# A three-layer Macaron kernel: ternary weight pieces scaled and clamped one step apart, down's passes moved, and the x1 loads queued ahead of the weight reloads

### Which function is being tuned?

```python
# x: (8, 4096, 1024); D = 1024, INNER = 4096
def _weight_quant(w):
    scale = 1.0 / jnp.clip(jnp.mean(jnp.abs(w)), 1e-05)
    return jnp.clip(jnp.round(w * scale), -1.0, 1.0) / scale
def _act_quant(x):
    scale = 127.0 / jnp.clip(jnp.max(jnp.abs(x), axis=-1, keepdims=True), 1e-05)
    return jnp.clip(jnp.round(x * scale), -128.0, 127.0) / scale
def _bitlinear(x, w):
    return jnp.einsum('bsi,oi->bso', _act_quant(x), _weight_quant(w))
def ffn(x):
    return _bitlinear(silu(_bitlinear(x, w_gate)) * _bitlinear(x, w_up), w_down)

x = x + 0.5 * ffn(_layernorm(x))
x = x + attn(_layernorm(x))   # four D x D projections, three cumulative sums over time
x = x + 0.5 * ffn(_layernorm(x))
```

### What does the change do?

The scaling and the clamp of a ternary piece become two functions, and the calls are placed so that a piece is scaled one step before it is clamped. The scaling goes in most cases to ScalarE; both are called in the middle of a step, behind the gate product, where they stood at its beginning.

```diff
-    def tern(dst, src, view, m, on_act, tok, clear):
+    def tern_scale(src, m, on_act, tok):
         whole = src.bitcast(I32)
         if on_act:
             S.need(tok, t_mean[m])
-            t = S.did(se.activation(out=whole, in_=src, func=AF.Copy, scale=rsc[m]))
+            return S.did(se.activation(out=whole, in_=src, func=AF.Copy, scale=rsc[m]))
...
+    def tern_clamp(dst, src, view, t, clear):
         V.need(t, clear)
-        return V.did(ve.tensor_scalar(out=dst, in0=view(whole), scalar1=-1.0, scalar2=1.0,
+        return V.did(ve.tensor_scalar(out=dst, in0=view(src.bitcast(I32)), scalar1=-1.0, scalar2=1.0,
                                       op0=ALU.max, op1=ALU.min, saturate=False))
...
+        if c == 0 and k == 1:
+            if p + 3 < 16 and p + 3 < 10:
+                piece_scale(1, p + 3, up_slot[p + 3], up_tok[p + 3], True)
+            elif p + 2 < 16 and p + 2 >= 10:
+                piece_scale(1, p + 2, up_slot[p + 2], up_tok[p + 2], False)
+            if p + 2 < 16:
+                up_clamp(p + 2)
```

```diff
-        d_late = [0] * 8 + [4] * 8
+        d_late = [0] * 8 + [4, 4, 2, 6, 4, 4, 4, 4]
-        prep_at = [0, 1, 0, 0, 1, 1, 1, 3, 2, 1, 1, 1, 1, 1, 2, 1]
+        prep_usual = [0, 1, 0, 0, 1, 1, 1, 3, 2, 1, 1, 1, 1, 1, 2, 1]
+        prep_late = [0] * 11 + [2, 4, 4, 4, 3]
...
-    abs_at = {7: [0], 8: [1], 9: [2], 10: [4], 11: [3, 5], 12: [6], 13: [7], 14: [8], 15: [9]}
-    load_at = {4: [0], 5: [1], 6: [2], 7: [4], 8: [5], 9: [3, 6], 10: [8, 9], 11: [7, 10], 12: [11], 13: [12, 13],
-               14: [14], 15: [15]}
+    abs_at = {8: [0], 9: [1], 10: [2], 12: [3, 4], 13: [5], 14: [6, 7], 15: [8, 13], 16: [12, 14], 17: [9, 15],
+              18: [10, 11]}
+    load_at = {4: [0], 5: [1], 6: [2], 8: [3, 4], 9: [5], 10: [6, 7], 11: [13], 12: [12, 8, 14], 13: [9, 15],
+               14: [11, 10]}
...
+    kept_at = {3: [3, 1], 4: [0, 2], 5: [4]}
+    tiles_at = {5: [12, 13], 6: [14, 15, 10], 7: [11, 16, 17], 8: [18, 19, 20], 9: [21, 22, 23]}
...
+            if p == 11 and k == 0:
+                for n in range(24, 32):
+                    tile_scale(n, False)
+                    tile_clamp(n)
```

```diff
             pj = project(c, dc)
-            if c == NA - 1 and dc in (3, 7):
-                h0 = 0 if dc == 3 else D
-                t_load(0 + dc // 4, ("g", dc // 4), WG, h0, h0 + D, PE.now(), t_store[0])
-                t_load(2 + dc // 4, ("u", dc // 4), WU, h0, h0 + D, PE.now(), t_store[1])
-                if dc == 7:
-                    t_load(4, ("g", 2), WG, 2 * D, 4 * D, PE.now(), t_store[0])
+            pj_end = PE.now()
         un = None
         if units and s >= units[0][2]:
             un = units.pop(0)
             if un[1] % 2 == 0:
                 resid2(un[0], un[1] // 2)
             tw = out_proj(un[0], un[1], 7)
+        if c == NA - 1 and dc in (3, 7):
+            if dc == 7:
+                resid2(c, 0)
+            h0 = 0 if dc == 3 else D
+            t_load(0 + dc // 4, ("g", dc // 4), WG, h0, h0 + D, pj_end, t_store[0])
+            t_load(2 + dc // 4, ("u", dc // 4), WU, h0, h0 + D, pj_end, t_store[1])
...
+    resid2(NA - 1, 1)
+    t_load(4, ("g", 2), WG, 2 * D, 4 * D, pj_end, t_store[0])
```

More of the change, by code:

```diff
@@ L150, in build_nc @@
     tq = [at(f"tq{i}", [128, 2, CT], I32, o + i * 2048) for i in range(2)]
-    abs_scr2 = at("absscr2", [128, 2048], BF16, o)
     o += 4096
@@ L161, in build_nc @@
     o += 2048
+    abs_scr2 = at("absscr2", [128, 2048], FP8, o - 2048)
     aq = [at(f"aq{i}", [128, 8, CT], BF16, o + i * 4096) for i in range(2)]
@@ L321, in abs_piece @@
         t = S.did(se.activation(out=slots[k][:, :] if scr is None else scr[:, :], in_=slots[k][:, :],
-                                func=AF.Abs, accum_out=asum[m][:, j:j + 1]))
+                                func=AF.Abs, accum_out=asum[m][:, j:j + 1], saturate=False))
         if scr is None:
@@ L352, in tern @@
             S.need(tok, t_mean[m])
-            t = S.did(se.activation(out=whole, in_=src, func=AF.Copy, scale=rsc[m]))
-        else:
-            V.need(tok, t_mean[m])
-            t = V.did(ve.tensor_scalar(out=whole, in0=src, scalar1=rsc[m], scalar2=None, op0=ALU.mult))
+            return S.did(se.activation(out=whole, in_=src, func=AF.Copy, scale=rsc[m]))
+        V.need(tok, t_mean[m])
+        return V.did(ve.tensor_scalar(out=whole, in0=src, scalar1=rsc[m], scalar2=None, op0=ALU.mult))
+    def tern_clamp(dst, src, view, t, clear):
         V.need(t, clear)
-        return V.did(ve.tensor_scalar(out=dst, in0=view(whole), scalar1=-1.0, scalar2=1.0,
+        return V.did(ve.tensor_scalar(out=dst, in0=view(src.bitcast(I32)), scalar1=-1.0, scalar2=1.0,
                                       op0=ALU.max, op1=ALU.min, saturate=False))
@@ L370, in build_nc, with piece_scale, piece_clamp, tern_piece @@
     half_tok = {}
-    def tern_piece(m, j, k, tok):
-        t = tern(piece_dst(m, j), slots[k][:, :], lambda ap: shaped(ap, m), m, (False, j % 3 != 0, True)[m], tok,
-                 over(m, j))
+    def piece_scale(m, j, k, tok, on_act):
+        slot_tok[k] = tern_scale(slots[k][:, :], m, on_act, tok)
+    def piece_clamp(m, j, k):
+        t = tern_clamp(piece_dst(m, j), slots[k][:, :], lambda ap: shaped(ap, m), slot_tok[k], over(m, j))
         slot_tok[k] = t
         t_tern[m, j] = [t]
+    def tern_piece(m, j, k, tok):
+        piece_scale(m, j, k, tok, False)
+        piece_clamp(m, j, k)
     d_xr = [sem("d_xr0"), sem("d_xr1")]
@@ L581, in quant_scale @@
             sl = ring(c, j)
-            V.need(s2_tok[c], tq_free[j % 2], abs_free[0])
+            V.need(s2_tok[c], tq_free[j % 2])
             t = V.did(ve.tensor_tensor(out=tq[j % 2][:, :, :], in0=hs[sl][:, :, :],
@@ L668, in ffn_phase @@
             d_at = d_late if late else d_usual
+            prep_at = prep_late if late else prep_usual
             for p in range(NP):
-                extra(c, p, False)
+                extra(c, p, 0)
                 if c > 0 and p == (11 if late else 4):
@@ L691, in ffn_phase @@
                     tsl, b = gate_mul(c, p, tg, k)
+                extra(c, p, 1)
                 if prev is not None:
@@ L715, in ffn_phase @@
                     next(pg, None)
-                extra(c, p, True)
+                extra(c, p, 2)
             for _ in pg:
@@ L732, in build_nc @@
         abs_piece(0, j, j, gate_tok[j], abs_scr)
-        if j > 0:
+        for _ in range((0, 0, 0, 0, 2, 2, 2, 2, 2, 2, 2, 1, 0, 0, 0, 0)[j]):
             next(pg0)
     t_mean[0] = mean_of(0)
-    up_slot = {6: 8, 7: 9, 8: 10, 0: 11, 4: 12, 9: 13, 10: 14, 11: 15, 1: 4, 2: 5, 3: 6, 5: 7}
+    up_slot = {6: 8, 7: 9, 8: 10, 0: 11, 4: 12, 9: 13, 11: 14, 10: 15, 1: 4, 2: 5, 3: 6, 5: 7}
     up_tok = {}
@@ L756, in build_nc, with up_clamp @@
     t_store = []
-    def up_tern(j):
+    def up_clamp(j):
         k = up_slot[j]
-        tern_piece(1, j, k, up_tok[j])
+        piece_clamp(1, j, k)
         if j in (1, 2, 3, 5):
@@ L764, in up_tern @@
             up_tok[n] = load_piece(1, n, k)
-    up_tern(0)
-    up_tern(1)
+    piece_scale(1, 0, up_slot[0], up_tok[0], False)
+    piece_scale(1, 1, up_slot[1], up_tok[1], True)
+    up_clamp(0)
+    up_clamp(1)
+    piece_scale(1, 2, up_slot[2], up_tok[2], True)
     for _ in pg0:
         pass
-    dn_order = list(range(6, 16)) + list(range(6))
-    dn_slot = dict(zip(dn_order, [8, 9, 10, 15, 8, 9, 10, 15, 8, 4, 9, 10, 15, 5, 6, 7]))
+    dn_order = list(range(5, 16)) + list(range(5))
+    dn_slot = dict(zip(dn_order, [8, 9, 10, 15, 8, 9, 10, 4, 8, 9, 4, 10, 15, 5, 6, 7]))
     dn_tok = {}
@@ L777, in dn_load, with dn_abs @@
         dn_tok[j] = load_piece(2, j, dn_slot[j])
-    def dn_abs(i, scr):
+    def dn_abs(i):
         j = dn_order[i]
-        abs_piece(2, j, dn_slot[j], dn_tok[j], scr)
-    abs_at = {7: [0], 8: [1], 9: [2], 10: [4], 11: [3, 5], 12: [6], 13: [7], 14: [8], 15: [9]}
-    load_at = {4: [0], 5: [1], 6: [2], 7: [4], 8: [5], 9: [3, 6], 10: [8, 9], 11: [7, 10], 12: [11], 13: [12, 13],
-               14: [14], 15: [15]}
+        if i < 11:
+            abs_piece(2, j, dn_slot[j], dn_tok[j], None)
+        else:
+            abs_free[0] = qx_free[0]
+            abs_piece(2, j, dn_slot[j], dn_tok[j], abs_scr2)
+            qx_free[0] = abs_free[0]
+    abs_at = {8: [0], 9: [1], 10: [2], 12: [3, 4], 13: [5], 14: [6, 7], 15: [8, 13], 16: [12, 14], 17: [9, 15],
+              18: [10, 11]}
+    load_at = {4: [0], 5: [1], 6: [2], 8: [3, 4], 9: [5], 10: [6, 7], 11: [13], 12: [12, 8, 14], 13: [9, 15],
+               14: [11, 10]}
     def stage_free(sl):
@@ L789, in stage_free @@
         return [t for t in (slot_tok[k], half_tok.get((k, 0)), half_tok.get((k, 1))) if t is not None]
-    half = {}
-    for k, off in ((15, O_XR), (10, O_H + 2 * 8192), (7, O_WD + 3 * 8192)):
+    half = {(16, 0): xp[0], (16, 1): xp[1]}
+    for k, off in ((15, O_XR), (10, O_H + 2 * 8192), (6, O_WD + 2 * 8192), (7, O_WD + 3 * 8192)):
         for i in range(2):
```

(72 more changed lines are left out.)

### What does the profiler show before the change?

How to read it: one execution, slowest core, us unless ns; L and a number is a source line. 1 busy time by engine, 2 the same in 40 slices (tenths; PEclk the granted TensorE clock), 3 DMA queues, 4 the chain that set the end, 5 groups by cost and what they waited for, 6 DMA issues and landing times.

```text
span 3659.5 us, 58738 instructions; the slowest of 8 cores (3635.2 to 3659.5 us)
## 1 busy us (share of the span) xinstructions
PE 3293.3 (90%) x23558; PEld 2301.9 (63%) x23558; DVE 2489.8 (68%) x4638; ACT 1770.5 (48%) x2460; POOL 257.1 (7%) x466
## 2 busy tenths in 40 slices
PE   0367999999999999987989875999999999999998
PEld 0254777777777777743434433777777777777775
DVE  3557666677777776649999984766666666666664
ACT  4575444444444444438888862444444444444442
POOL 0000000000000000004444431000000000000000
PEclk9978999999999999999999997999999999999999
DMA  7753320011110001351222223310111010111000
GB/s 223 233 175 133 127 81 36 35 41 55 39 35 36 36 35 36 73 124 41 81 104 81 93 81 104 110 35 36 37 40 35 36 36 35 36 53 47 36 24 35
DMA packets 82174, 253.36 MB, mean 69 GB/s; under 512 B 9201, under 2 KB 13297, under 8 KB 81394
## 3 DMA queue, kind: packets, MB, share of 16 engines
q1 hardware_dynamic: 74336, 240.15, 19.1%
q0 software_dynamic: 4160, 8.39, 1.5%
q10 hardware_dynamic: 3410, 1.07, 0.1%
HBM read 195.05 MB, written 62.91 MB: 70 GB/s over the span
## 4 chain that ended last, share of the span: by engine, by line
PE 74%; DVE 12%; ACT 7%; DMA 2%; SPq 2%; issue 2%; POOL 0%; DVEq 0%; POOLq 0%; ACTq 0%
PE ps L616 24%; PE ps L497 22%; PE ps L489 21%; PE ps L949 4%; SPq L116 2%; PE ps L1072 2%; DVE kv L994 1%; DVE hring L524 1%; DMA xrb<-x1s 1%; ACT L965 1%; PE ps L437 1%; ACT L1007 1%; DVE xr L628 1%; ACT stg L353 1%; DVE kk L1041 1%
## 5 line engine op out<-in xcount | busy, mean ns | idle before, releaser
L489 PE MATMUL ps<-aq,wg 128*128 128x256 bf16 x8192 | 998.6, 276 | 51.5 <-DVE wu L358 29.3
L497 PE MATMUL ps<-aq,wu 128*128 128x256 bf16 x8192 | 983.2, 273 | 8.3 <-DVE hring L524 8.3
L616 PE MATMUL ps<-wd,hring 128*128 128x512 fp8e4 x4096 | 953.9, 381 | 21.8 <-ACT hring L593 10.6
L489 PEld LDWEIGHTS ps<-aq,wg 128*128 128x128 fp8e4 x8192 | 806.6, 99 | 222.9 <-issue 59.6
L497 PEld LDWEIGHTS ps<-aq,wu 128*128 128x128 fp8e4 x8192 | 803.5, 98 | 108.8 <-issue 12.5
L518 ACT ACTIVATE pp<-pp 128x512 f32<-128x512 f32 x512 | 322.0, 629 | 960.9 <-DVE pp L511 959.4
L511 DVE TENSOR_TENSOR pp<-ps,cgb 128x512 f32<-128x512 f32 x512 | 352.3, 688 | 609.6 <-PE ps L489 607.8
L616 PEld LDWEIGHTS ps<-wd,hring 128*128 128x128 bf16 x4096 | 401.4, 98 | 425.6 <-issue 29.5
L528 ACT ACTIVATE pp<-hring 128x512 f32<-128x512 f32 x512 | 322.4, 630 | 282.1 <-DVE hring L524 282.1
L524 DVE TENSOR_TENSOR hring<-ps,pp 128x512 f32<-128x512 f32 x512 | 352.3, 688 | 155.4 <-PE ps L497 118.1
L593 ACT CAST hring<-tq 128x512 bf16<-128x512 int32 x512 | 311.9, 618 | 162.0 <-DVE tq L583 162.0
(11 more groups left out here) (133 smaller groups left out, 2532.6 us busy)
## 6 DMA issues: line engine op xcount, KB each, us to landing
stg<-wut SPq DMA_DIRECT2D x20, 1024.0 KB, 12.8
stg<-wgt SPq DMA_DIRECT2D x16, 1024.0 KB, 19.3
stg<-wdt SPq DMA_DIRECT2D x16, 1024.0 KB, 5.9
xr<-x SPq DMA_DIRECT2D x32, 512.0 KB, 6.7
x1s<-xr SPq DMA_DIRECT2D x32, 512.0 KB, 2.8
xt<-x1s SPq DMA_DIRECT2D x32, 512.0 KB, 6.4
xrb<-x1s SPq DMA_DIRECT2D x32, 512.0 KB, 4.0
x2s<-xrb SPq DMA_DIRECT2D x32, 512.0 KB, 2.9
```

Source lines behind the costliest of these rows:

```text
L489: last = te.matmul(out=ps[:, g_bank[k], t2 * CT:(t2 + 1) * CT], lhsT=WG[:, ic, i0:i0 + 128], rhs=aq[c % 2][:, ic, :], start=(ic == 0), sto ...
L497: last = te.matmul(out=ps[:, u_bank[k], t2 * CT:(t2 + 1) * CT], lhsT=WU[:, ic, i0:i0 + 128], rhs=aq[c % 2][:, ic, :], start=(ic == 0), sto ...
L616: last = te.matmul(out=bank(4 + hf), lhsT=hq[sl][:, i2, t2 * 128:(t2 + 1) * 128], rhs=WD[:, 2 * pr + i2, hf * 512:(hf + 1) * 512], start=( ...
```

### How fast was the old version?

| | us |
|---|---|
| median of 3 runs (lowest to highest) | 3664.54 (3659.07 to 3708.47) |
| the profiled execution's own time | 3660.68 |
| its span on the slowest core, which the rows are from | 3659.5 |
| TensorE busy | 3293.3 (90%) |
| VectorE busy | 2489.8 (68%) |
| ScalarE busy | 1770.5 (48%) |

### Faster or slower?

New time over old: 0.9873, so faster.

The changed kernel takes 3619.35 us (median of 4 runs, 3607.11 to 3809.86), the kernel before 3661.81 us (median of 4, 3654.26 to 3708.47). The ratio is 0.9873, with a 95% interval of 0.9825 to 0.9922: about 42 us by the medians, inside the range of 3580 to 3640 us, but 13 us above the 3606 us that were forecast.

The account below looks back on a forecast made before the run. The prediction took TensorE to bound the kernel except at the start and the end of attention, where it waits. From 3664 us it took off 38 and 20 for 3606 us, 8 times in 10 between 3580 and 3640.

Parts of the forecast that it names:

- Chunk 0: Start, chunk 0: scaled a step ahead, held by the sum of VectorE's work, 70 to 80 us instead of 97; gain 20 us.
- Chunk 1 up to the last clamp: Chunk 1, steps 3 to 11: 58 us of VectorE work where they last 78; another 20 us, together about 38.
- The burst of eight tiles: Chunk 1, step 11: VectorE turns eight tiles alone, about 12 us while TensorE waits, already part of the 20 us.
- The gain at the last clamp carried whole to chunk 2: From last down clamp to chunk 2: the sum took off the start's full 38 us, with no loss behind the clamp.
- the packing: Behind step 11: the burst and the preparation packed behind it stall chunk 2; named only as a risk for the other side.
- The first step where it was: Start: TensorE's first step stood at 149 us, and the sum held no term for its moving.
- The end of attention, 20 us: End of attention: x1 loads put in front of weight reloads take back about 20 us of VectorE's 24.4 us wait.
- the last weight reload: End of attention: the wait for the last up reload, 5.6 us, stays.
- The other side: the loads limit the start: Start: loads set the limit, another 31 MB after 140 us; with other losses 3670 us or more; slower by over 2%: 0.04.

Follow-up runs that it names:

- undisturbed runs: Three runs each without slow state or profiling loss: changed kernel 3607.11, 3609.4 and 3606.1 us; kernel before 3654.26, 3659.07 and 3664.54 us.

### Why was the prediction right in its size of gain, and where its sum was off?

The main cause of the 42 us (46 by the medians of the cores' marks) is twofold. ScalarE's scaling of the ternary pieces is done one step ahead of VectorE's clamp, so that VectorE no longer waits for it: with up's pieces scaled and clamped in one step again, at its beginning as in the kernel before, the cores' median end came 17.2 us later (3620.3 against 3603.1 us). And the x1 rows are loaded ahead of the weight reloads: with that order alone undone, phase 3 began 31.3 us behind the last projection instead of 13.6, and the kernel took 3625.86 us, where the undisturbed runs of the changed one took 3606 to 3609. That these runs meet the forecast of 3606 us is in part luck: it was worked out from a kernel before of 3664 us, which took 3659 and 3654 in its other undisturbed runs, and by the medians of the cores 46 of the forecast 58 us came.

- **Chunk 0, forecast at 70 to 80 us instead of 97, a gain of 20.** Right in the number, less so in how it was reached. It went from 100.2 to 75.4 us (medians of the cores), and to 95.3 us with only up's scaling and clamp put back into one step. The forecast added up VectorE's work, 70 us, and took that for the length of the chunk. But VectorE was busy for 61.5 us of 74.6 (core 1), and for 61.6 us of 99.9 before: preparation was put too high (at 15 us, its operations add up to 11), two scalings were left out (six on VectorE, not four), and 13.1 us of waits stayed, 7.2 us of them for gate's matmuls and 4.8 for ScalarE. The two errors nearly cancel. What shortened the chunk is the wait ahead of up's clamps, from 28.3 to 0.2 us, less the 3 us by which the others grew.
- **Chunk 1 up to the last clamp, another 20, together 38.** Right in size at that point: the last clamp moved by 36.4 us, from 345.5 to 309.1, and chunk 1 up to it took 82.6 us where it took 100.7. But the 20 us were to come from steps 3 to 11, as 58 us of VectorE's work in place of 78 us; they took 66.4 instead of 77.8 us, and the other 6.7 came in steps 0 to 2, which the forecast left out. Here too VectorE did not work through: it was busy for 53.2 us of 66.8 (core 1). Of the 18.1 us, 9 us are the tiles' scaling one step ahead: with tiles scaled and clamped in one step, VectorE waited 11.3 us for ScalarE again and the last clamp came 9.1 us later, counted from the first step. What the tiles' buffers and the preparation moved out of these steps bring was not taken apart. The burst of eight tiles was put at 12 us, and step 11 to last clamp took 16 (293.1 to 309.1): the last four tiles are reloaded only as the first four are clamped, and the chain has one or two such waits for a load in it, of 4.1 to 8.0 us (on core 5 of 7.6 and 6.7 us).
- **The gain at the last clamp carried whole to chunk 2.** This is the step that failed. Chunk 2 begins only 28.4 us earlier. The load for the preparation of its rows needs the buffers of the last tiles, and it stands in the queue behind the store of chunk 0's rows, so that it began 4 us after the last clamp (core 1); then the preparation is itself what chunk 2 waits for: 39.9 us from last clamp to chunk 2, 31.9 before, and 30.7 with this preparation left out. The prediction named the packing as a risk for the other side, and priced it at nothing in its sum. Some 8 us.
- **The first step where it was.** The forecast took this for granted, and it is wrong by 6.5 us: it moved from 144.6 to 151.1 us. The new interleaving puts the copy of the first quantized input, which waits for a small bias load behind 16 MB of weights, ahead of five of gate's absolute sums on ScalarE. With the old interleaving alone put back, the first step began at 142.4 us, and the kernel took 3598.56 us. Against the undisturbed runs of the changed kernel that is some 9 us: a line of the diff that I passed over as bookkeeping cost nearly a third of what the start gained (28.4 us).
- **The end of attention, 20 us.** Right, a little high. From the last projection to phase 3 it takes 13.6 us, 31.3 with the old order: 17.7 us; phase 3 is 3.3 us longer (1397.8 against 1394.5). About half of that is the last weight reload, whose wait the prediction had said would stay: by the cores' medians TensorE waits 4.6 us for it in the changed kernel and 2.8 with the old order; the other half was not taken apart. So 14 us net, and 16 with the projections themselves, which take 1.8 us less (594.2 against 596.0) with the new order. The Trainium skill, page "DMA: Bandwidth & Descriptors", section "Queues, rings and completion order", says that on each DMA engine descriptors are consumed in ring order. The trace agrees: with the reloads in front, a 512 KB x1 load took 14.4 us where the median of its kind is 4.9.
- **The other side: the loads limit the start.** They do not. With chunk 0 slowed by 19.9 us and all loads the same, the last clamp came 18.6 us later; loads that set it would have held it in place. On every core the chain has no load in it from 205 to 286 us. From 214 to 294 us 61% of it (core 1) are ScalarE's absolute sums and scalings and most of the rest is ScalarE's other work: with its waits gone, VectorE hands the stretch over to ScalarE, which is busy for 66.8 of the 80 us from 200 to 280 us. The forecast did not have that.

In numbers of the same marks: 38 and 20 were forecast, 28.4 and about 17 came. The 10 us that are missing at the start are the late first step (6.5) and the preparation (8), against 4.9 us more than forecast in chunks 0 and 1.

### What carries over to other kernels?

When two engines turn one item one after another inside a step, give the first of them a step's lead. The wait that goes (28.3 us here) was close to the gain and above it (24.8 us came); the sum of the slower engine's work (61.5 us in a chunk that then took 74.6) was a floor for the stretch and not its length, since its other waits stay or grow and the first engine can become the limit. Then follow the gain past the point where the old bottleneck ended: work that was moved out of the crowded stretch is now due behind it, and its chain of small operations and one late load, held up in the queue by a store that waits for something else, can be what the next stage waits for. In an engine's program order, everything behind an instruction that waits for a load waits too, so a changed interleaving deserves the same look as a moved transfer.

### What did the runs show of the hardware?

A bias copy of 2 KB, issued on the queue behind sixteen 1 MB weight loads, was in the chain with 9.74 us and came to its end at 68.8 us (core 1 of the changed kernel); whatever stands behind its reader pays for that.

A core can lose clock amid steady work: 0.80 of full speed from 1900 to 2000 us on core 1, 358 matmuls instead of 406 in 100 us, with 93.7 us of busy TensorE. That lies between the two levels of 1.2 and 2.4 GHz. At the start the changed kernel also got more clock, with denser work on TensorE: 0.94 and 379 matmuls from 180 to 240 us, where the kernel before had 0.78 and 268 on the same core. Over chunk 0 it was 0.83 before and 0.98 after, and 0.86 with up's scaling and clamp put back into one step, so the lower clock came and went with the waits; what it added to the gain was not measured by itself.
